# The list of slots built by one-hot products in PSUM, instead of by scatters into a table in HBM

**Profiler page.** How to read it: one execution, slowest core, us unless ns; L and a number is a source line. 1 busy time by engine, 2 the same in 40 slices (tenths; PEclk the granted TensorE clock), 3 DMA queues, 4 the chain that set the end, 5 groups by cost and what they waited for, 6 DMA issues and landing times. The chain is left out here.

```text
span 1450.5 us, 30112 instructions
## 1 busy us (share of the span) xinstructions
PE 1319.2 (91%) x10714; PEld 914.8 (63%) x10715; DVE 748.0 (52%) x1679; ACT 518.6 (36%) x1033; POOL 441.3 (30%) x391
## 2 busy tenths in 40 slices
PE   1599999999999986988999989999999979999998
PEld 1467776777677755756677645555555547777775
DVE  4478778887878767842333333333333323323333
ACT  3444444444444425322222234444444421111111
POOL 0233443344333420077200012112221222444433
PEclk9699999999999988999999999999999989999999
DMA  5224423343334235234222433333333341454333
GB/s 167 92 70 156 141 105 127 129 164 105 113 128 170 101 138 199 88 88 89 88 87 88 75 119 114 116 116 111 108 114 116 115 129 62 164 188 172 130 131 117
DMA packets 94525, 174.94 MB, mean 121 GB/s; under 512 B 21504, under 2 KB 27776, under 8 KB 94464
## 3 DMA queue, kind: packets, MB, share of 16 engines
q1 hardware_dynamic: 79008, 136.49, 27.7%
q0 software_dynamic: 13248, 36.78, 9.2%
q10 hardware_dynamic: 2208, 0.82, 0.2%
HBM read 117.28 MB, written 56.77 MB: 120 GB/s over the span
## 5 line engine op out<-in xcount | busy, mean ns | idle before, releaser
L1270 PE MATMUL gu<-xT,WG 128*128 128x256 f16 x3072 | 350.9, 275 | 21.9 <-DMA x1s<-x_dram 11.5
L1270 PEld LDWEIGHTS gu<-xT,WG 128*128 128x128 f16 x3072 | 303.0, 99 | 73.9 <-DVE WD L1555 12.2
L1281 PE MATMUL rgu<-WG,xh 128*128 x876 | 213.6, 380 | 5.7 <-issue 5.7
L1251 POOL DMA_INDIRECT xg<-xn_dram,idx x76 | 72.3, 952 | 406.1 <-DVE idx L1246 390.4
L1288 PE MATMUL yp<-WD,ah 128*128 128x512 f16 x512 | 156.0, 387 | 19.6 <-DVE al L1699 19.6
L1694 DVE SCALAR_TENSOR_TENSOR actv<-gu,up_inv,sg 128x512 f32<-128x512 f32 x64 | 48.0, 749 | 210.9 <-ACT sg L1531 210.7
L1281 PEld LDWEIGHTS rgu<-WG,xh 128*128 128x128 f16 x876 | 85.9, 98 | 94.9 <-issue 11.1
L1531 ACT ACTIVATE sg<-gu,gate_inv 128x512 f32<-128x512 f32 x64 | 43.7, 683 | 267.1 <-PE gu L1270 267.1
L655 PE MATMUL ring<-hh,qkvT 128*128 128x256 f16 x512 | 116.3, 276 | 6.0 <-DVE hl L973 6.0
L655 PE MATMUL ring<-hl,qkvT 128*128 128x256 f16 x512 | 116.2, 275 | 0.0
L1944 DVE TENSOR_TENSOR alr<-rat,ahr 128x256 f16<-128x256 f32 x72 | 30.6, 425 | 160.9 <-ACT ahr L1910 160.9
(11 more groups left out here) (240 smaller groups left out, 2246.2 us busy)
## 6 DMA issues: line engine op xcount, KB each, us to landing
y_dram<-ysb SPq DMA_DIRECT2D x72, 256.0 KB, 3.1
xl<-in_L_attn_x SPq DMA_DIRECT2D x16, 512.0 KB, 4.3
xn_dram<-xn SPq DMA_DIRECT2D x16, 512.0 KB, 6.4
wraw<-in_L_ffn_w_gate_up SPq DMA_DIRECT2D x16, 512.0 KB, 6.7
xT_dram<-x SPq DMA_DIRECT2D x16, 512.0 KB, 2.8
xr<-in_L_attn_x SPq DMA_DIRECT2D x16, 512.0 KB, 5.9
x_dram<-x SPq DMA_DIRECT2D x32, 256.0 KB, 2.1
xT<-xT_dram SPq DMA_DIRECT2D x16, 512.0 KB, 6.3
```

The source lines that it names most:

```text
L1251: pool.indirect_dma_start(out=xg[:, par], out_offset=None, in_=xn_dram, in_offset=bass.IndirectOffsetOnAxis(ap=idx[:, par, 0:1], axis=0)). ...
L1270: ins = pe.matmul(gu[:, h, f * tokens:(f + 1) * tokens], w[:, kk, b, a0:a0 + P], x[:, kk, a], start=(kk == 0 and (a, b) == PASSES[0]), sto ...
L1281: ins = pe.matmul(gu[bank][:], x(kk, a), w[:, 0, kk, b, :], start=(i == 0), stop=(i == len(done) - 1))
```

**Timings so far.**

- median time: 1455.96 us
- the profiled execution: its time, its span: 1452.18 us, 1450.5 us
- TensorE busy, weight loads: 1319.2 us (91%), 914.8 us (63%)
- VectorE, ScalarE, GpSimd busy: 748.0 us (52%), 518.6 us (36%), 441.3 us (30%)
- mean granted TensorE clock: 0.972 of full speed
- DMA: 174.94 MB, mean 121 GB/s
- the 64 scatters (GpSimd): 64.6 us, 1009 ns of one
- chain that ended last, largest parts: gu 12%, yp 6% of the span

**Computes.**

```python
x = hidden_states.reshape(-1, 512)                 # 4096 tokens
probs = jax.nn.softmax(x @ w_gate, axis=-1)        # 8 experts
topk_w, topk_ids = jax.lax.top_k(probs, 2)
topk_w = topk_w / jnp.sum(topk_w, axis=-1, keepdims=True)
combine = jnp.sum(topk_w[..., None] * jax.nn.one_hot(topk_ids, 8, dtype=x.dtype), axis=1)
act = silu(gate) * up                              # gate, up = x @ w_gate_up[e]
routed = sum over e of combine[:, e] * (act @ w_down[e])
shared = (silu(x @ sh_gate) * (x @ sh_up)) @ w_sh_down     # width 1024
return routed + shared
```

**Patch.** The pair's slot is split into its row (slot & 127) and its tile. In the loop of `shared(0)`, steps 2 to 5, each group of each step handles four of the 64 columns of pairs: VectorE compares rows and tiles with counters (one-hot), GpSimd multiplies the tile's one-hot by token and by weight, and TensorE adds four fp32 products, 128x128 by 128x152, to one PSUM bank, after the group's down product. Two copies at the end of the stage take the bank into `slots`. The table, its blanking, the scatters and the load are removed.

```diff
 # TensorE, at the end of each group, behind down(...)
+if half == 0 and isinstance(i, int) and i == 2 * GROUPS - 1:
+    pe.wait_ge(zero_ready, 1)
+    pe.matmul(slot_ps[...], ones[:], sent[:, 0, 0]..., start=True, stop=False,
+              skip_group_check=True).then_inc(sent_used, 1)
+if half == 0 and not isinstance(i, int):
+    c_ = unit(q, par, g) - 2 * GROUPS
+    pe.wait_ge(sent_ready, c_ + 1)
+    for m in range(PAIRS):                                   # PAIRS = 4
+        ins = pe.matmul(slot_ps[...], at_row[:, g % 2, m], sent[:, g % 2, m]..., start=False, stop=False,
+                        skip_group_check=True)
+    ins.then_inc(sent_used, 1)
 # VectorE
-v.tensor_copy(posi[:], R["posk"]).then_inc(payload_ready, 1)
+link(v.tensor_copy(posi[:], R["posk"]))
+link(v.tensor_single_scalar(rowi[:], posi[...], P - 1, ALU.bitwise_and))
+v.tensor_copy(rowf[:], rowi[:]).then_inc(row_ready, 1)
+v.wait_ge(row_ready, 1)
+link(v.tensor_tensor(tilef[:], R["posk"]..., rowf[:], ALU.subtract))
+v.tensor_scalar(tilef[:], tilef[:], 1.0 / P, None, ALU.mult).then_inc(tile_ready, 1)
+def place_pairs(q, par, g):
+    chunk = GROUPS * (2 * (q - 1) + par) + g
+    some, b = bass.ds(PAIRS * chunk, PAIRS), g % 2
+    v.wait_ge(sent_used, chunk + 1 if g == 0 and par == 0 else chunk)
+    v.tensor_tensor(at_row[:, b], row_no[...], rowf[:, some]..., ALU.is_equal)        # 128 x 512
+    v.tensor_tensor(at_unit[:, b], unit_no[...], tilef[:, some]..., ALU.is_equal
+                    ).then_inc(unit_ready, 1)                                         # 128 x 304
 # VectorE's step, per group: activations; at g == 0 token_outputs; then
                             for piece in pieces(g, early(q, par)):
                                 low_routed(q, par, piece)
+                            if half == 0 and not isinstance(i, int):
+                                place_pairs(q, par, g)
                             if half == 0 and last and g == 1:
-                                v.wait_ge(slot_in, 16)
+                                v.wait_ge(sent_used, TOPK * TT // PAIRS + 1)
+                                v.tensor_copy(slots[:].bitcast(F32)[:, :, 1], slot_ps[:, 1])
+                                v.tensor_copy(slots[:, :, 0], slot_ps[:, 0]).then_inc(slots_ready, 1)
+                                v.wait_ge(slots_ready, 1)
 # GpSimd
-pool.wait_ge(payload_ready, 1)
-pool.wait_ge(blank_out, 16)
-for kk in range(TOPK):
-    for t in range(TT):
-        pool.indirect_dma_start(
-            out=slot_dram, out_offset=bass.IndirectOffsetOnAxis(ap=posi[:, kk, t:t + 1], axis=0),
-            in_=payload[:, kk, t, :], in_offset=None).then_inc(slot_out, 16)
+pool.wait_ge(units_ready, 1)
+pool.memset(sent[:, 0, 0], 0.0).then_inc(zero_ready, 1)
+def place_pairs(q, par, g):
+    chunk = GROUPS * (2 * (q - 1) + par) + g
+    pool.wait_ge(unit_ready, chunk + 1)
+    pool.tensor_tensor(sent[:, b, :, 0], at_unit[:, b], tokens[:, some]..., ALU.mult)     # 128 x 304
+    pool.tensor_tensor(sent[:, b, :, 1], at_unit[:, b], weights[:, some]..., ALU.mult
+                       ).then_inc(sent_ready, 1)                                          # 128 x 304
+with pool.Fori(1, HALF // 2 - 1) as q:
+    for par in range(2):
+        for g in range(GROUPS):
+            place_pairs(q, par, g)
 # SyncE
-sp.wait_ge(const_ready, 1)
-sp.dma_start(slot_dram..., blank[:]).then_inc(blank_out, 16)
-sp.wait_ge(slot_out, 16 * TOPK * TT)
-sp.dma_start(slots[:], slot_dram...).then_inc(slot_in, 16)
```

More of the change, by code:

```diff
@@ L115, in build @@
     y_dram = nc.dram_tensor("y_dram", [SLOT_TILES * P, C], F32, kind="Internal").ap()
-    slot_dram = nc.dram_tensor("slot_dram", [(SLOT_TILES + AHEAD) * P, 2], I32, kind="Internal").ap()
     out_steps = out.rearrange("b (n p) c -> n p b c", p=P)
@@ L1209, in experts @@
     ident, ones, logits, wmax = k["ident"], k["ones"], k["logits"], k["wmax"]
-    x1_steps, out_steps, xT_dram, xn_dram, y_dram, slot_dram = (
-        k[x] for x in "x1_steps out_steps xT_dram xn_dram y_dram slot_dram".split())
+    x1_steps, out_steps, xT_dram, xn_dram, y_dram = (
+        k[x] for x in "x1_steps out_steps xT_dram xn_dram y_dram".split())
     w_gu, w_dn, w_sgu, w_sdn, NCH, B = (k[x] for x in "w_gu w_dn w_sgu w_sdn NCH B".split())
@@ L1293, in experts @@
         FIRST, REST = range(0, 6), range(6, 3 * KT)
+        PAIRS = TOPK * TT // (GROUPS * (HALF - 4))
         def shared(half):
@@ L1323, in shared @@
                             base=[EXPERTS], ends=[EXPERTS], pos=[TT, EXPERTS], posk=[TOPK, TT], unitf=[UNITS],
-                            steps128=[TT], unit_no=[UNITS], earlier=[P]).items():
+                            steps128=[TT], earlier=[P]).items():
                         size = 1
@@ L1339, in shared @@
                         "p (n e) -> p n e", e=EXPERTS)
-                    payload = sb(c, f"payload_{half}", [P, TOPK, TT, 2], I32)
-                    blank = sb(c, f"blank_{half}", [P, UNITS * 2], I32)
+                    tokens = sb(c, f"tokens_{half}", [P, TOPK * TT])
+                    weights = sb(c, f"weights_{half}", [P, TOPK * TT])
+                    rowi = sb(c, f"rowi_{half}", [P, TOPK * TT], I32)
+                    rowf = sb(c, f"rowf_{half}", [P, TOPK * TT])
+                    tilef = sb(c, f"tilef_{half}", [P, TOPK * TT])
+                    row_no = sb(c, f"row_no_{half}", [P, P])
+                    unit_no = sb(c, f"unit_no_{half}", [P, UNITS])
+                    late = WG[:, GROUPS + EXPERTS - 2:].rearrange("p g k s c -> p (g k s c)").bitcast(F32)
+                    at_row = xg[:].rearrange("p b (m r) -> p b m r", m=PAIRS)
+                    at_unit = late[:, 0:2 * PAIRS * UNITS].rearrange("p (b m n) -> p b m n", b=2, m=PAIRS)
+                    sent = late[:, 2 * PAIRS * UNITS:6 * PAIRS * UNITS].rearrange("p (b m v n) -> p b m v n", b=2, m=PAIRS, v=2)
+                    slot_ps = c.enter_context(nc.psum_tensor("slot_ps", [P, 2, UNITS], F32))
                     rp = c.enter_context(nc.psum_tensor("rp", [P, 2, TT * EXPERTS], F32))
@@ L1349, in shared @@
                     counts_ready = sem(c, "counts_ready")
[L1350 to L1353, removed]
+                    row_ready = sem(c, "row_ready")
+                    tile_ready = sem(c, "tile_ready")
+                    unit_ready = sem(c, "unit_ready")
+                    sent_ready = sem(c, "sent_ready")
+                    sent_used = sem(c, "sent_used")
+                    slots_ready = sem(c, "slots_ready")
+                    zero_ready = sem(c, "zero_ready")
+                    units_ready = sem(c, "units_ready")
                 else:
@@ L1423, in step @@
                             raw_routed(q, par)
-                            if last:
-                                sp.wait_ge(slot_out, 16 * TOPK * TT)
-                                sp.dma_start(slots[:], slot_dram.rearrange("(a p) b -> p a b", p=P)).then_inc(slot_in, 16)
                         if not last:
@@ L1434, in step @@
                             load(q1, p1)
-                        if first and half == 0:
-                            sp.wait_ge(const_ready, 1)
-                            sp.dma_start(slot_dram.rearrange("(p a) b -> p (a b)", p=P), blank[:]).then_inc(blank_out, 16)
                         for u in range(B):
@@ L1450, in _ @@
                     run_steps(sp, step)
-                    if half == 0:
-                        sp.wait_ge(slot_in, 16)
                     for u in range(B):
@@ L1494, in step @@
                                 pe.matmul(rp[:, 1, :], ones[:], flat, start=True, stop=True).then_inc(counts_ready, 1)
+                            if half == 0 and isinstance(i, int) and i == 2 * GROUPS - 1:
+                                pe.wait_ge(zero_ready, 1)
+                                pe.matmul(slot_ps[:].rearrange("p b n -> p (b n)"), ones[:],
+                                          sent[:, 0, 0].rearrange("p b n -> p (b n)"), start=True, stop=False,
+                                          skip_group_check=True).then_inc(sent_used, 1)
[3 more added lines that the diff above has]
+                                for m in range(PAIRS):
+                                    ins = pe.matmul(slot_ps[:].rearrange("p b n -> p (b n)"), at_row[:, g % 2, m],
+                                                    sent[:, g % 2, m].rearrange("p b n -> p (b n)"), start=False, stop=False,
+                                                    skip_group_check=True)
+                                ins.then_inc(sent_used, 1)
                     run_steps(pe, step)
@@ L1514, in high_routed @@
                         if isinstance(e, int):
+                            if e == EXPERTS - 2 and i == 0:
+                                act.wait_ge(sent_used, TOPK * TT // PAIRS + 1)
                             high_part(place, par, i, wscale[:, 0:1], wscale[:, 1:2])
@@ L1641, in send @@
```

(57 more changed lines are left out.)

**Estimate beforehand.** TensorE was taken to bound the shared expert's first half; -16.6 + 16.3 + 4 x (6.3 + 2.9 - 1.1) = +32 us gave 1488 us. It predicted 1486 us, range 1473 to 1499, slower 0.89.

**After the run.** Run time went up by 1.8%.

The changed kernel takes 1480.81 us (median; 1478.79 to 1482.1) against 1453.81 us of the kernel before in the same runs (1449.7 to 1457.62): a ratio of 1.0185, with a 95% interval of 1.0168 to 1.0202. It is 27 us slower.

What follows compares the result with a forecast made beforehand.

Steps and rivals of the forecast that it cites:

- taking the scatters away: Shared expert's first half: without scatters the first two steps cost what the last two do, 16.6 us less.
- the final load of the table: The load of the table that the change removes: it ended nothing, so no time was counted for it.
- the 64 fp32 products: Added on TensorE, 152 columns each: 0.255 us a product, 1.02 us a group, 16.3 us in all.
- TensorE would wait 6.3 us in each step: At g = 0, products ahead of the next gu wait for compares behind weight pieces: 6.3 us idle in four steps.
- the half clock behind each wait: After the idle at g = 0, TensorE at half clock loses some 2.9 us more in each of four steps.
- the present idle of 1.1 us: TensorE's present idle of about 1.1 us goes in each of the four steps.
- the other groups would not wait: Groups other than g = 0 have 7.8 us from activation to product and do not wait.
- the strongest way to not slower: Weights land early enough or the wait at g = 0 goes unfelt: about 1452 us; faster 0.07, within 0.2% 0.04.

**Why the prediction was right.**

The main cause is shown. TensorE takes its work in order, and the change put products in front of its next gate-and-up products which wait, at the first group of each of four steps, for VectorE's compares; these stood behind two weight pieces that wait for a DMA. TensorE idled 24.45 us in four waits, and ran at half clock behind each. With the compares moved ahead of the pieces, and nothing else changed, the time fell from 1480.8 to 1446.2 us (32.4 us less, when each is set against the kernel before of its own runs), and the waits came to 0.35 us.

**That taking the scatters away would bring steps 2 and 3 to the price of 4 and 5, 16.6 us less.** Right in mechanism, a little too much. With the scatters alone left out the kernel before took 13.2 us less by the medians and 14.85 us less in the four steps (146.35 to 131.5): steps 2 and 3 gave 15.15 us, and steps 4 and 5 took 65.2 us instead of 64.9.

**That the final load of the table ended nothing.** It ended no wait, but it was probably not free. From the store of step 6 to that of step 7 stand 26.8 us before and 25.4 after. In the kernel before, the table's 76 KB were asked for right behind that step's weights and took 11.7 us to land; the 512 KB of weights took 7.7 us, against 6.3 in the changed kernel, and TensorE waited 1.47 us for the activations behind them, against nothing. The kernel without scatters, which keeps this load, has the same 7.7 us and a wait of 1.46. No run took this load alone away, and one run without it (one slot product a group, compares first) waited 2.09 us in that step all the same, so its price of about 1.4 us is argued and not shown. The forecast had nothing for it.

**That the 64 fp32 products cost 1.02 us a group, 16.3 us in all.** Measured 1.03 us a group, 16.5 us. The page FP8 and Floating Point Precision of the Trainium skill (section "TensorE Precision Notes") counts four passes for a true fp32 product, and the trace agrees, as an fp16 product of 256 columns takes 0.109 us (5.24 us for 48), which for 152 columns and four passes gives 0.259 us against 0.258 measured.

**That TensorE would wait 6.3 us in each step for compares behind the weight load.** Right: 6.82, 5.80, 6.04 and 5.79 us, 24.45 in all, where the forecast had 25.2. The forecast chain from the end of the pieces to the products was 2.74 us; in step 4 it was 2.57 us (727.99 to 730.56).

**That the half clock behind each wait costs 2.9 us.** Right in mechanism, too much in size. It was read off a stretch of down products, and is not a constant. In step 4 it was 1.16 us on the slot products and 1.39 us on gu, 2.55 us. The same reading gives 1.85, 2.40, 2.55 and 2.77 us in the four steps, 9.6 in all against 11.6 forecast. The longest wait, 6.82 us in step 2, had the shortest stretch behind it. With TensorE kept busy through the waits by products that nobody reads, the four steps took 9.5 us less (the kernel 9.3 us by the medians, 7.0 against the kernel before of the same runs), which is the same size.

**That the present idle of 1.1 us before a down product would go.** Right: it comes to 5.5 us (1.4 a step) in the four steps of the kernel before without scatters, and is absent after, since TensorE arrives later than the activations.

**That the other groups would not wait.** Right: the four waits are all of TensorE's idle time in the four steps.

The sum in the four steps is then -14.8 + 16.5 + 24.45 + 9.6 - 5.5 = +30.2 us, against +32 forecast. The traces have +30.1 between the starts of the gu products beside the same stores (176.46 against 146.35 us), +29.3 between the stores themselves, and +28.9 over the whole span; by the medians it is +27.0. That the sum came out within 2 us of the forecast is in part luck: the scatters gave 1.8 us less than forecast, the half clock cost 2 us less, and these two errors cancel. The predicted time was 1486 us, 2 us under the forecast's own sum of 1488 without a reason given; the measured is 1480.8. Of the 5 us between them, 2 lie in the kernel before, from whose 1455.96 us the forecast was reckoned, and which took 1453.81 in the runs beside the change.

**That the strongest way to not slower was a wait at the first group that goes unfelt, at about 1452 us.** It did not happen by itself; made to happen, by the other order on VectorE, it gave 1446.2 us, 5.4 us under the kernel before of the same runs. The forecast's 1452 was 4 us under the 1455.96 from which it was reckoned.

**What to carry to other kernels.**

Work taken from an engine that does not set the time (here 64 scatters on GpSimd) and given to the one that does must be priced twice: for its length, and for what it waits for where it stands in that engine's order. Follow its input back to the slowest thing in front of it in each queue; here two compares, 1.1 us together, became a wait of 6 us because they stood behind weight pieces that wait for a load, and two lines moved gave back 32 to 35 us. Ask also what the old work did to others: the scatters had cost 13 us by making loads late. And where a wait of several microseconds on TensorE can't be avoided, add the half-clock stretch behind it, sized by the work that will run in it.

**What the runs showed of the hardware.**

- Scatters of 128 rows of 8 bytes carried almost nothing (0.01 MB in 16 us), yet a load of 512 KB on another queue landed in 11.7 us beside them and in 6.5 us without them.
- TensorE idle for 5.8 to 6.8 us came back at half clock (0.54 granted in the 5.5 us behind); with 5.8 us of products that nobody reads in the same place it stayed at 1.00, and the four steps were 9.5 us shorter for doing more.
- Leaving out 12.4 us of TensorE's products, once nothing waited, gave back only 7.0 us in the steps between the stores (7.75 between gu products): 3.3 us of the rest came back as waits.
